# One gathered column of every second attention chunk, fetched row by row by SyncE

### Which function is being tuned?

```python
h = (x_flat @ W_gat).reshape(M, HEADS, NUM_EXPERTS)
a_src = (h * att_src).sum(-1)
a_dst = (h * att_dst).sum(-1)
e = jax.nn.leaky_relu(a_src[src] + a_dst[dst], negative_slope=0.2)
e_max = jax.ops.segment_max(e, dst, num_segments=M)
ee = jnp.exp(e - e_max[dst])
denom = jax.ops.segment_sum(ee, dst, num_segments=M)
alpha = ee / (denom[dst] + 1e-16)
msg = h[src] * alpha[:, :, None]
agg = jax.ops.segment_sum(msg, dst, num_segments=M)
# agg -> layer norm -> scores -> top 2 of 4 experts -> weighted sum of expert outputs
```

### What does the change do?

In chunks 1, 3, 5 ... 27, column 31 is left out of GpSimd's gathers: 14 of 1024. SyncE fetches its 128 rows with one DMA each, 1792 in all. The row numbers of those columns are loaded from the sorted list in DRAM into one partition at the start of the stage, VectorE masks and shifts them, and SyncE loads them into registers eight at a time. The rows of chunk 1 are fetched first of all; then, after the stores of step n, half of the 128 rows of a later chunk. VectorE waits for these rows too.

```diff
+    ROWWISE = 14
+    by_rows = lambda n, j: n % 2 == 1 and n < 2 * ROWWISE and j == C - 1
+    by_gpsimd = lambda n: sum(not by_rows(m, j) for m in range(n % RING, n + 1, RING) for j in range(C))
...
                 for j in range(C):
+                    if by_rows(n, j):
+                        continue
                     gp.indirect_dma_start(out=got[:, n % RING, j, :], out_offset=None, in_=table,
...
         def _(sp):
+            with nc.allow_non_contiguous_dma(reason="2048 numbers of rows, once"):
+                sp.dma_start(listed[0:1, :, :].bitcast(F32), gat_list.rearrange("(p c) e -> p (c e)", p=P).rearrange(
+                    "p (m s) -> s m p", s=2 * C)[2 * C - 1:2 * C, 0:ROWWISE, :]).then_inc(rows_listed, 16)
...
+            def fetch_rows(n, lo, hi):
+                m = n // 2
+                if n >= RING:
+                    sp.wait_ge(used, SET + n - RING + 1)
+                for p in range(lo, hi):
+                    if p % CH == 0:
+                        at = load_values(nc, sp, listed[0:1, m, p:p + CH], NP - 1)
+                    sp.dma_start(got[p:p + 1, n % RING, C - 1, :], table[bass.ds(at[p % CH], 1), :]).then_inc(rowwise[m % 2], 16)
+
+            sp.wait_ge(list_ready, SET + 1)
+            fetch_rows(1, 0, P)
             for n in range(STEPS):
                 store_run(n)
                 if 0 < n <= UNITS:
                     store_y(n - 1)
+                if n % 2 == 0 and n + 3 < 2 * ROWWISE:
+                    fetch_rows(n + 3, 0, P // 2)
+                if n % 2 == 1 and n + 2 < 2 * ROWWISE:
+                    fetch_rows(n + 2, P // 2, P)
...
+            ve.wait_ge(rows_listed, 16)
+            numbers = listed[:, :, :].rearrange("o m p -> o (m p)")
+            link(v.tensor_scalar(numbers, numbers, (1 << FIELD) - 1, None, ALU.bitwise_and))
+            v.tensor_scalar(numbers, numbers, float(-FIELD_BASE), 0.0, ALU.add, ALU.max).then_inc(list_ready, 1)
             ve.wait_ge(adst_in, 16)
...
-                ve.wait_ge(gathered[r], 16 * C * (n // RING + 1))
+                ve.wait_ge(gathered[r], 16 * by_gpsimd(n))
+                if by_rows(n, C - 1):
+                    ve.wait_ge(rowwise[n // 2 % 2], 16 * P * (n // 4 + 1))
```

More of the change, by code:

```diff
@@ L1422, in expert_weights, with attention_experts @@
             space[:, n1:n1 + n2].rearrange("p (e m d) -> p e m d", e=EXPERTS, m=HM), n1 + n2)
-def attention_experts(nc, t, first, second, res, slots, table, y_all, x1, out, par3, W_b1, W_b2):
+def attention_experts(nc, t, first, second, res, slots, gat_list, table, y_all, x1, out, par3, W_b1, W_b2):
     STEPS = 32
@@ L1447, in attention_experts @@
         staged = second[:, 2 * HM * TOK:2 * HM * TOK + 2 * GRP * D].rearrange("p (k a b) -> p k a b", k=2, b=D)
+        listed = second[0:1, 2 * HM * TOK + 2 * GRP * D:2 * HM * TOK + 2 * GRP * D + ROWWISE * P].bitcast(I32).rearrange("o (m p) -> o m p", p=P)
         pick = first[:, 0:NB * P].rearrange("p (b l) -> p b l", l=P)
@@ L1498, in attention_experts @@
         gathered = some("gathered", RING)
+        rows_listed, list_ready = sem("rows_in_list"), sem("list_ready")
+        rowwise = some("rows_in", 2)
         run_out, y_out, hid_done, hid_used = (some(n, 2) for n in ("run_out", "y_out", "hid_done", "hid_used"))
@@ L1887, in build @@
                        a["L0_ffn_W1"], a["L0_ffn_W2"])
-        attention_experts(nc, t, first, second, res, slots, gat_table, y_all, x1, out,
+        attention_experts(nc, t, first, second, res, slots, lists[1], gat_table, y_all, x1, out,
                           (a["L0_ffn_b_gat"], a["L0_ffn_ln_gamma"], a["L0_ffn_ln_beta"]), a["L0_ffn_b1"], a["L0_ffn_b2"])
```

### What did one profiled run look like?

How to read it: one execution, slowest core, us unless ns; L and a number is a source line. 1 busy time by engine, 2 the same in 40 slices (tenths; PEclk the granted TensorE clock), 3 DMA queues, 4 the chain that set the end, 5 groups by cost and what they waited for, 6 DMA issues and landing times. The chain is left out here.

```text
span 6448.8 us, 79469 instructions
## 1 busy us (share of the span) xinstructions
PE 3526.4 (55%) x11172; PEld 2651.4 (41%) x11173; DVE 2721.6 (42%) x6813; ACT 2015.7 (31%) x4828; POOL 4113.1 (64%) x4336
## 2 busy tenths in 40 slices
PE   5212655566565565565666566655534666666520
PEld 3211444445444444444444454444424444444310
DVE  9894343335433333533333443333364222222226
ACT  6002333334333333433333343333332111111100
POOL 0015777777677777277777647777735777777771
PEclk9556778877777777877777777778766888888755
DMA  1003333333333333233333333333314122222244
GB/s 55 0 25 111 107 107 107 107 107 100 108 107 107 107 107 107 81 107 107 107 107 107 87 98 107 107 107 107 107 48 130 37 43 43 43 43 43 43 110 155
DMA packets 332423, 570.54 MB, mean 88 GB/s; under 512 B 90580, under 2 KB 225160, under 8 KB 332024
## 3 DMA queue, kind: packets, MB, share of 16 engines
q0 software_dynamic: 187328, 424.81, 24.6%
q1 hardware_dynamic: 144824, 143.22, 6.8%
HBM read 487.06 MB, written 80.66 MB: 88 GB/s over the span
## 5 line engine op out<-in xcount | busy, mean ns | idle before, releaser
L1014 POOL DMA_INDIRECT region<-gnn_table,gnn_idx x3088 | 2924.5, 947 | 1225.1 <-issue 976.8
L1127 PE MATMUL g_ps<-region,g_hot 128*128 x6656 | 2319.9, 525 | 1571.0 <-SPq L991 1534.3
L1127 PEld LDWEIGHTS g_ps<-region,g_hot 128*128 128x128 f32 x6656 | 1785.8, 275 | 2105.2 <-issue 1726.5
L1194 DVE TENSOR_TENSOR region<-region,g_ps 128x256 f32 x3328 | 1399.9, 421 | 2367.2 <-PE g_ps L1127 1915.2
L1025 ACT ACTIVATE g_away<-iota_f,gnn_node 128x128 f32<-128x128 f32 x3328 | 1017.2, 388 | 2407.2 <-PE g_ps L1127 2394.2
L1518 POOL DMA_INDIRECT x_got<-gat_table,gat_idx x1024 | 977.9, 955 | 312.1 <-issue 312.1
L1579 PE MATMUL x_ps<-region 128*128 128x448 f32 x896 | 412.0, 620 | 382.5 <-ACT region L1629 377.1
L1031 ACT ACTIVATE g_hot<-g_away 128x1024 f32<-128x1024 f32 x416 | 439.6, 1057 | 13.1
L1579 PEld LDWEIGHTS x_ps<-region 128*128 128x128 f32 x896 | 195.0, 221 | 586.5 <-ACT region L1629 396.8
L1682 DVE TENSOR_TENSOR x_e<-x_got,x_adst 128x128 f32<-128x128 f32 x32 | 9.8, 305 | 952.9 <-DMA x_got<-gat_table,gat_idx 952.9
L1591 PE MATMUL x_ps<-region 128*128 128x256 f32 x1568 | 344.5, 380 | 25.0 <-DVE region L1712 25.0
(11 more groups left out here) (352 smaller groups left out, 2036.3 us busy)
## 6 DMA issues: line engine op xcount, KB each, us to landing
region<-gnn_table SPq DMA_DIRECT2D x6144, 1.0 KB
region<-gnn_table,gnn_idx POOLq DMA_INDIRECT x3088
gnn_table<-region SPq DMA_DIRECT2D x28, 896.0 KB, 4.6
y<-region SPq DMA_DIRECT2D x28, 896.0 KB, 4.2
region<-y SPq DMA_DIRECT2D x28, 896.0 KB, 11.7
x_got<-gat_table,gat_idx POOLq DMA_INDIRECT x1024, 2.4
res<-x_run SPq DMA_DIRECT2D x32, 384.0 KB, 2.7
region<-in_x SPq DMA_DIRECT2D x7, 896.0 KB, 9.8
```

Source lines behind the costliest of these rows:

```text
L1014: gp.indirect_dma_start(out=got[:, n % GOT_RING, :], out_offset=None, in_=table, in_offset=bass.IndirectOffsetOnAxis(ap=t.gnn_idx[:, n:n + ...
L1127: last = nc.tensor.matmul(half(4 * k, j), hot[:, k, j, :], got[:, bass.ds(slot[j], 1), :].rearrange("p a b -> p (a b)"), start=True, stop= ...
L1194: ins = v.tensor_tensor(m, m, half(4 * k, j), ALU.add)
```

### What were the times without the change?

| what | value |
|---|---|
| median of 3 runs | 6467.07 us (6453.12 to 6470.36) |
| the profiled execution, its time | 6450.45 us |
| its span | 6448.8 us |
| GpSimd's gathers of the attention stage | 1024, first at 4948.7 us, last at 6237.4 us |
| one such gather, min / median / max | 940 / 944 / 1914 ns |
| idle time of GpSimd before them | 312.1 us, all of it "issue" |
| share of `got`'s gathers in the chain that ended last | 15% of the span |
| columns landing, issue to landing, median | 2.4 us |

### What did the forecast say?

GpSimd's gathers were taken to set the attention stage's pace: 6467 - 17.5 (14 gathers removed) + 2 (VectorE's added operations) gave about 6452 us, stated as 6450 us because the earlier median seemed high, range 6434 to 6466 us.

### Faster or slower?

The edit hardly moved the run time (-0.23%).

The changed kernel took 6451.24 us (median of 9 runs, 6449.03 to 6454.29) beside 6467.07 us before (median of 9 runs on the same chip): 15.8 us less, ratio 0.9977, 95% interval [0.9968, 0.9987]. The forecast time was 6450 us, and the change is a small gain of 0.24%; the interval reaches from 0.13% to 0.32%.

The account below looks back on a forecast made before the run.

Parts of the forecast that it names:

- GpSimd is the pace, at 1.25 us for a column, and everything behind moves up: Attention stage: 14 of 1024 gathers removed, 0.95 us plus 0.30 us gap each, so the last ends 17.5 us sooner.
- VectorE's preparation of the row numbers stretches a few gathers, charged at 2 us: Ahead of the first scan: two short one-partition VectorE operations seem to stretch a few GpSimd gathers; 2 us added.
- SyncE keeps up, at 0.52 us a row taken from its work in a graph layer: Attention chunks: 64 rows take 33 us against 39 to 40 us of gathers, leaving room for some 5 us of stores.
- about 80 us to hand: Start of the attention stage: chunk 1's column takes SyncE 66 us from the start, with about 80 us available.
- No contention between the 1792 small transfers and the gathers: Attention stage: gathers expected unslowed by SyncE's rows, as in the graph layer, where they kept 0.95 + 0.30 us.
- The strongest way to the other side: First 28 chunks: SyncE's row costs over 0.62 us and sets the pace, ending near 6495 us; slower overall given 0.09.
- 14 pairs of chunks that take 84.5 instead of 80 us each: First 28 chunks, at 0.66 us a row: 14 pairs take 84.5 us and more instead of 80, ending near 6495 us.
- The median of before was thought to be near the upper end of its runs: Whole kernel: earlier runs spread over 17 us with a high median, so about 6452 us was stated as 6450 us.
- The sum without that correction: Whole kernel: 6467 - 17.5 + 2, about 6452 us, before allowing for the median's place among the earlier runs.

### Why was the prediction right?

The main cause of the measured gain is that GpSimd, which sets the pace of the attention stage by issuing its gathers one after another, issues 14 fewer: with those 14 left out and nothing put in their place the kernel was 17.0 us faster (6437.93 against 6454.97 us). The work that the change adds takes little of that back: with SyncE fetching all its rows into a tile of its own, beside all 1024 gathers, the kernel took 6457.24 us, 2.3 us more by the medians (interval of the ratio 0.9993 to 1.0011, so this isn't told from nothing). 17.0 - 2.3 = 14.7 us; the change itself measured 15.8 us on one chip and 15.2 us on another.

- GpSimd is the pace, at 1.25 us for a column, and everything behind moves up. Right: GpSimd's idle time ahead of the gathers is nothing but issue in both profiles, and from the first gather to the end of the last the stage shrank from 1292.4 to 1276.1 us in a pair of profiles from one chip.
- VectorE's preparation of the row numbers stretches a few gathers, charged at 2 us. Right in kind and somewhat high in size: the two gathers under the two operations took 1.50 and 1.51 us instead of 0.94, 1.1 us together, and the kernel with the preparation alone took 1.2 us more than before. An effect of this size lies inside the interval of the times (ratio 1.0002, from 0.9993 to 1.0011); only the trace shows it. The Trainium skill, "SBUF — State Buffer", section "SBUF: two separate sides", says that GpSimd writes the descriptors of its DMAs itself and is locked out of a port that it shares with VectorE while some VectorE operations run. The trace agrees as far as it goes: GpSimd's gathers stretch under VectorE's operations, SyncE's row fetches keep 0.52 us, the first 128 of them too, which ran partly beside VectorE's four long scans.
- SyncE keeps up, at 0.52 us a row taken from its work in a graph layer. Right: 64 rows took 33 us against a chunk of 39 to 40 us, the first 128 took 66.1 us, and later in the stage SyncE waited 2 to 3 us for VectorE ahead of each chunk's store of the scan. The prediction left out that the start is late: the numbers had to land and be prepared, and the first row was issued 13 us after the first gather (4975.2 against 4961.9 us). The 128 rows were all issued by 5041.3 us, 79 us after the first gather, where the prediction had about 80 us to hand. VectorE began chunk 1 at 5048.7 us, when GpSimd's gathers had landed, and SyncE worked its lag off in the following chunks.
- No contention between the 1792 small transfers and the gathers. Right: the median gather took 944 ns with them and without them on one chip.
- The strongest way to the other side, that a row costs over 0.62 us and SyncE becomes the pace, did not come about. Its figures were off, though. Late in the stage SyncE waited about 4.3 us for VectorE in each chunk (31.1 and 28.9 us in the 14 chunks from 5500 to 6050 us) beside 33.4 us of rows: room for some 13% on a row's price, so SyncE would fall behind from about 0.59 us a row, an estimate, and not from 0.62. And 14 pairs of chunks that take 84.5 instead of 80 us each are 63 us more, which would end near 6530 us and not 6495. No run fetched rows at such a price.
- The median of before was thought to be near the upper end of its runs, which moved the forecast from 6452 to 6450 us. That was wrong, if harmless: with nine runs of the kernel before it stayed at 6467.07 us, and it was the profiled execution, 6450.45 us, that was out of the common. The sum without that correction, about 6452 us, was as close to the 6451.24 us measured. That 6450 us lies 1.2 us from it is partly luck, as the correction had no ground.

What stays open is why the first profile of the changed kernel had longer gathers than all others: a median of 947 ns in the attention stage, where the others had 944 or 945 ns, and of 949 ns in the graph layers, which the change doesn't touch, where the others had 946 or 947 ns. Neither the transfers nor the program make it, as a second profile of the same changed kernel on another chip had 944 ns; the chip or that execution remains, and no run tells these apart.

### What carries over to other kernels?

When one engine's issue rate is the stage, a unit of work moved to an engine that has room is worth its full issue time, no more: 14 of 1024 gathers are 17.5 us of 6467. Count the room of the receiver per chunk, not on average over the stage; here 64 rows a chunk at 0.52 us left SyncE some 4 us of a chunk of 39 to 40 us, so by this count, which no run tried further, little more would have fitted. Count the receiver's late start too, which took up nearly all the room of the first column. And compare stages, on one chip: single executions of the unchanged kernel took from 6450.45 to 6470.36 us on the first chip, which is more than the gain.

### What did the runs show of the hardware?

- An operation of VectorE on one partition (1 x 1792 integers, 1.08 us) stretches a gather that GpSimd is issuing as surely as one on 128 partitions does: 1.50 us, or 1.93 us where one gather lies under two such operations, instead of 0.94. Four scans of 128 x 1024, 8.8 us in a row, stretch four gathers to 1.9 us and more. The first of these ends 3.0 us after the scans begin in every profile, so it takes from 1.84 to 2.96 us, depending on where it stands then: an execution can win or lose 1 us by that alone.
- The same kernel's median was 6467.07, 6454.97 and 6461.67 us in three comparisons, up to 12 us apart, while within each of them most runs lay within a few us. A gain of 15.8 us shows only against the kernel before on the same chip.
